# Rounded gate and up products in 20 of 24 expert steps, and layer 1's scan operands in PSUM

## The edit

Gate and up of steps 4 to 23 are computed from operands in a rounded float32 format: ScalarE copies the weights into it (whi), GpSimd subtracts to get the rest (wlo), and the normalized tokens are split in the same way (xsp). TensorE then adds three products, rest x high, high x high and high x rest, in place of one float32 product, 24 matmuls a step in place of 16. Steps 0 to 3 stay as they were. Step 4 is split just after layer 0's loop. Down runs three steps behind. Layer 1's decay, B and C stay in PSUM, one state in each of 16 steps, and VectorE, not GpSimd, multiplies by B and weighs the experts. The ternary rounding is two ScalarE passes in place of one of ScalarE and one of VectorE. Gate/up and down weights come in transfers of their own (512 and 256 KB), down's behind.

```diff
+NGU = 5
+NDW = 6
+NSP = 4
+NACT = 4
+LAG = 3
...
-TERNARY = {3: (0, 0), 5: (0, 1), 7: (0, 2), 9: (0, 3), 12: (1, 0), 15: (1, 1), 18: (1, 2), 21: (1, 3)}
+TERNARY = {5: (0, 0), 6: (0, 1), 7: (0, 2), 8: (0, 3), 10: (1, 0), 11: (1, 1), 12: (1, 2), 13: (1, 3),
+           17: (2, 0), 18: (2, 1), 19: (2, 2), 20: (2, 3)}
+FIRST = 4
+EARLY = 5
+SUMS = {4: 1, 14: 2}
+SUMED = {4: 0, 9: 1, 15: 2}
+STATE = {5 + k + k // 4: k for k in range(DS)}
+YACC = {s + NSP: k // 2 - 1 for s, k in STATE.items() if k % 2 and k > 1 and s + NSP < STEPS}
...
+        rawgu = sb("rawgu", [P, NGU, GUW])
+        rawd = sb("rawd", [P, NDW, DWW])
+        whi = sb("whi", [P, NSP, GUW], F32R)
+        wlo = sb("wlo", [P, NSP, GUW], F32R)
+        xsp = sb("xsp", [P, KD, 2, L], F32R)
+        act = work[:, 0:NACT]
...
+            for s in range(FIRST, NGU):
+                load_gate_up(s)
             load_ffn(0)
-            for s in range(STEPS):
-                load_step(s)
-                if s == 8:
-                    load_ffn(1)
-                if s == 17:
-                    sp.wait_ge(sm("wq_done"), 4)
-                    load_ffn(2)
+            for s in range(FIRST):
+                load_gate_up(s)
+            for s in range(NDW):
+                load_down(s)
+            load_ffn(1)
+            for s in range(NGU, STEPS):
+                load_gate_up(s)
+                if s - 4 >= NDW:
+                    load_down(s - 4)
+            for s in range(STEPS - 4, STEPS):
+                load_down(s)
...
+            def rest_of(s, parts=(0, 1)):
+                for i in parts:
+                    z = slice(i * GUW // 2, (i + 1) * GUW // 2)
+                    pool.wait_ge(sm("hi_done"), 2 * (s - FIRST) + i + 1)
+                    if s >= NSP + FIRST:
+                        pool.wait_ge(sm("gu_ready"), s - NSP + 1)
+                    pool.tensor_tensor(wlo[:, s % NSP, z], rawgu[:, s % NGU, z], whi[:, s % NSP, z].bitcast(F32), ALU.subtract
+                                       ).then_inc(sm("lo_done"), 1)
...
+            for s in range(EARLY, STEPS):
+                rest_of(s)
+                if s in YACC:
+                    yacc(YACC[s])
+            for m in range(len(YACC), NPAIR):
+                yacc(m)
...
+            def round_up(s, parts=(0, 1)):
+                act_e.wait_ge(sm(f"ld_gu{s % NGU}"), 16 * (s // NGU + 1))
+                if s >= NSP + FIRST:
+                    act_e.wait_ge(sm("gu_ready"), s - NSP + 1)
+                for i in parts:
+                    z = slice(i * GUW // 2, (i + 1) * GUW // 2)
+                    A(whi[:, s % NSP, z], rawgu[:, s % NGU, z], ACT.Copy).then_inc(sm("hi_done"), 1)
...
-            def signs(m, i):
+            def ternary(m, i):
                 z = slice(512 * i, 512 * (i + 1))
                 act_e.wait_ge(sm("wstat_ready"), m + 1)
-                A(wq[m][:, z], wst[m][:, z], ACT.Sign, bias=wstat[:, 1, m:m + 1]).then_inc(sm("sign_done"), 1)
+                link(A(wst[m][:, z], wst[m][:, z], ACT.Identity, scale=wstat[:, 1, m:m + 1], bias=rnd[:]))
+                A(wq[m][:, z], wst[m][:, z], ACT.Sign, bias=nrnd[:]).then_inc(sm("wq_done"), 1)
...
+                if EARLY <= s + NSP < STEPS:
+                    round_up(s + NSP)
+                if STATE.get(s + 1):
+                    exp_dA(1, STATE[s + 1])
+                if j == 2 and c + 2 < NCH:
+                    pick_experts(c + 2)
+                if s in TERNARY:
+                    ternary(*TERNARY[s])
+                    if TERNARY[s] == (0, 3):
+                        act_e.wait_ge(sm("wq_done"), 4)
+                        act_e.dma_start(wst[2], a["wffn"][2]).then_inc(sm("ld_wst2"), 16)
+                if s in SUMS:
+                    sum_abs(SUMS[s])
...
+            def spread_BC1(k):
+                if k:
+                    pe.wait_ge(sm("bmul1_done"), k)
+                if k and k % 2 == 0:
+                    pe.wait_ge(sm("cmul1"), k // 2)
+                if k % 2:
+                    for i in range(2):
+                        pe.matmul(PS[:, BB, L + i * OWN:L + (i + 1) * OWN], pickrow(DS + k - 1 + i), CS[1][:, L - OWN:], start=True, stop=True)
+                pe.matmul(PS[:, BB, 0:L], pickrow(k), CS[1][:], start=True, stop=True).then_inc(sm("bc1_spread"), 1)
...
+            def gate_up_plain(s):
+                pe.wait_ge(sm(f"ld_gu{s % NGU}"), 16 * (s // NGU + 1))
                 if s >= 2:
                     pe.wait_ge(sm("umul_done"), s - 1)
-                w4 = raw_of(s)[:, 0:GUW].rearrange("p (k g f) -> p k g f", k=KD, g=2)
-                for g in halves:
+                w4 = rawgu[:, s % NGU].rearrange("p (k g f) -> p k g f", k=KD, g=2)
+                for g in range(2):
                     for b in range(SB):
                         for k in range(KD):
                             ins = pe.matmul(PS[:, 2 * g + s % 2, b * L:(b + 1) * L], w4[:, k, g, b * P:(b + 1) * P], xT[:, k, :],
                                             start=(k == 0), stop=(k == KD - 1))
+                ins.then_inc(sm("gu_ready"), 1)
...
+            def gate_up(s, halves=(0, 1)):
+                if s == FIRST:
+                    pe.wait_ge(sm("xlo_ready"), 1)
+                pe.wait_ge(sm("lo_done"), 2 * (s - FIRST + 1))
+                pe.wait_ge(sm("umul_done"), s - 1)
+                h4, l4 = split_of(s)
+                for g in halves:
+                    for b in range(SB):
+                        to = PS[:, 2 * g + s % 2, b * L:(b + 1) * L]
+                        f = slice(b * P, (b + 1) * P)
+                        for k in range(KD):
+                            pe.matmul(to, l4[:, k, g, f], xsp[:, k, 0], start=(k == 0), stop=False)
+                            for i in range(2):
+                                ins = pe.matmul(to, h4[:, k, g, f], xsp[:, k, i], start=False, stop=(i == 1 and k == KD - 1))
...
+            gate_up_plain(3)
+            for s in range(LAG, STEPS + LAG):
                 c, j = divmod(s, CSTEPS)
-                if 2 < s < STEPS:
+                if LAG < s < STEPS:
                     gate_up(s)
-                down(s - 2)
-                if s < STEPS:
-                    if j == 2 and c + 1 < NPAIR:
-                        spread_BC1(c + 1)
-                    if s in (9, 21):
-                        pe.wait_ge(sm("combB_ready"), c + 1)
-                        sum_weights(1 + s // 21)
-                    if s == 11:
-                        pe.wait_ge(sm("wstat_ready"), 2)
-                    if j == 2 and c + 1 < NCH:
-                        spread_comb(c + 1)
+                if s in SUMED:
+                    sum_weights(SUMED[s])
+                if s == LAG + 1:
+                    spread_comb(1)
+                elif j == 0 and LAG < s < STEPS:
+                    spread_comb(c)
+                down(s - LAG)
+                if s + 1 in STATE:
+                    if STATE[s + 1] == 0:
+                        pe.wait_ge(sm("bc_ready1"), 1)
+                        pe.wait_ge(sm("xhi_ready"), 1)
+                    spread_BC1(STATE[s + 1])
...
+            split_bc(1)
...
+            def weigh(s):
+                c = s // CSTEPS
+                v.wait_ge(sm("umul_done"), s + 1)
+                v.wait_ge(sm("cb_ready"), c + 1)
+                av = act[:, s % NACT].rearrange("p (b t) -> p b t", b=SB)
+                v.tensor_tensor(av, av, PS[:, COMB, 0:L].unsqueeze(1).broadcast_to([P, SB, L]), ALU.mult
+                                ).then_inc(sm("wmul_done"), 1)
+            def bmul1(k):
+                n = DS + k
+                v.wait_ge(sm("bc1_spread"), k + 1)
+                v.wait_ge(sm("scan_done"), n - NB + 1)
+                v.tensor_tensor(dBu[:, n % NB], du[1], PS[:, BB, 0:L].unsqueeze(1).broadcast_to([P, NH, L]),
+                                ALU.mult).then_inc(sm("bmul1_done"), 1)
             def cmul1(m):
                 v.wait_ge(sm("scan_done"), DS + 2 * m + 2)
-                if m >= 1:
-                    v.wait_ge(sm("yacc1"), m)
+                v.wait_ge(sm("bc1_spread"), 2 * m + 2)
+                if m >= 2:
+                    v.wait_ge(sm("yacc1"), m - 1)
                 for i in range(2):
-                    c = C1s[:, m % 2, i:i + 1, :].broadcast_to([P, NH, OWN])
-                    ins = v.tensor_tensor(prod1[:, i], hs[:, i, :, L - OWN:], c, ALU.mult)
+                    c = PS[:, BB, L + i * OWN:L + (i + 1) * OWN].unsqueeze(1).broadcast_to([P, NH, OWN])
+                    ins = v.tensor_tensor(prod1[m % 2][:, i], hs[:, i, :, L - OWN:], c, ALU.mult)
...
-            def ternary(m, i):
-                z = slice(512 * i, 512 * (i + 1))
-                v.wait_ge(sm("sign_done"), 4 * m + i + 1)
-                v.scalar_tensor_tensor(out=wq[m][:, z], in0=wst[m][:, z], scalar=wstat[:, 1, m:m + 1], in1=wq[m][:, z],
-                                       op0=ALU.is_gt, op1=ALU.min).then_inc(sm("wq_done"), 1)
             route()
             gate(0)
```

(219 more changed lines are left out.)

56 lines of the change are left out of this document (13 added, 43 removed).

## What the kernel has to compute

```python
# state-space block (layers 0 and 1): 256 channels, 16 states, 256 tokens
state = state * exp(delta * A) + (delta * u) * B_t
y_t = einsum('bdn,bn->bd', state, C_t)          # then (y + D*u) * silu(z)

# expert layer: all 64 experts for all tokens, weighed by combine (top 8, normed)
def body(acc, ws):
    wgu, wd, we = ws
    gu = x @ wgu
    gate, up = jnp.split(gu, 2, axis=-1)
    act = jax.nn.silu(gate) * up
    out = act @ wd
    return (acc + we[:, None] * out, None)

# last block: Hadamard turn, 8-bit activations, ternary weights
scale = jnp.clip(jnp.mean(jnp.abs(w)), EPS)
q = jnp.clip(jnp.round(w / scale), -1.0, 1.0) * scale
```

## Where the time went without the edit

| what | value |
|---|---|
| time, median of 3 (lowest, highest) | 210.65 us (210.09, 211.95) |
| the profiled execution's own time; its span on the slowest core | 211.32 us; 209.3 us |
| spans of the 8 cores | 206.8 to 209.3 us |
| TensorE busy (PE) / weight loads (PEld) | 195.1 us (93%) / 162.3 us (78%) |
| VectorE (DVE) / ScalarE (ACT) / GpSimd (POOL) busy | 146.3 (70%) / 94.5 (45%) / 99.3 us (47%) |
| chain that ended last, by engine | PE 68%, DVE 11%, issue 6%, POOL 5%, DMA 4%, ACT 2% |
| granted clock of TensorE, mean of the core | 0.992 |

### Profiler output for the unedited kernel

One profiled execution on the slowest core, in us unless ns is written; L12 is line 12 of the kernel. 1 busy time (PEld: TensorE's weight loads), 2 busy tenths in 40 slices (PEclk: granted clock), 3 DMA queues, 4 the chain that ended last, 5 costly groups with the idle time before them and its releaser, 6 DMA issues.

```text
span 209.3 us, 2801 instructions; the slowest of 8 cores (206.8 to 209.3 us)
## 1 busy us (share of the span) xinstructions
PE 195.1 (93%) x1006; PEld 162.3 (78%) x1007; DVE 146.3 (70%) x237; ACT 94.5 (45%) x192; POOL 99.3 (47%) x81
## 2 busy tenths in 40 slices
PE   5789899878999999999999999999999999988894
PEld 5667675555988888888888888888888888866682
DVE  0469999996584894767487494484485478787883
ACT  4369888892226541354432342242236336531231
POOL 1034885741007756757656656656655656051300
PEclk9969999999999999999999999999999999999999
DMA  5999992000000674444444395444500000000000
GB/s 108 273 300 347 337 346 110 0 0 0 3 0 0 230 276 150 150 150 150 153 150 150 126 335 195 150 150 149 156 0 0 0 0 3 0 0 0 0 3 25
DMA packets 5069, 24.48 MB, mean 117 GB/s; under 512 B 824, under 2 KB 952, under 8 KB 4672
## 3 DMA queue, kind: packets, MB, share of 16 engines
q1 hardware_dynamic: 5056, 24.31, 34.7%
HBM read 24.18 MB, written 0.13 MB: 116 GB/s over the span
## 4 chain that ended last, share of the span: by engine, by line
PE 68%; DVE 11%; issue 6%; POOL 5%; DMA 4%; ACT 2%; POOLq 1%; SPq 0%; DVEq 0%; ACTq 0%
PE banks L724 40%; PE banks L739 20%; DMA pb<-in_pb 4%; POOL dBu L283 4%; DVE hs L924 2%; DVE prod L934 2%; PE banks L602 1%; PE banks L634 1%; POOL rstd L274 1%; DVE stats L866 1%; PE banks L840 1%; PE banks L748 1%; POOL taps L296 1%; POOLq L83 1%; PE banks L828 1%
## 5 line engine op out<-in xcount | busy, mean ns | idle before, releaser
L724 PE MATMUL banks<-zt,raw 128*128 128x256 f32 x384 | 87.1, 380 | 0.0
L724 PEld LDWEIGHTS banks<-zt,raw 128*128 128x128 f32 x384 | 72.1, 190 | 9.3
L319 POOL TENSOR_TENSOR work<-work 128x512 f32<-128x512 f32 x22 | 37.6, 1711 | 54.0 <-DVE work L1023 54.0
L283 POOL TENSOR_TENSOR dBu<-du,BCs 128x512 f32<-128x512 f32 x30 | 41.8, 1404 | 7.2 <-ACT BCs L386 7.2
L739 PE MATMUL banks<-raw,work 128*128 128x256 f32 x192 | 45.0, 379 | 0.0
L1022 DVE SCALAR_TENSOR_TENSOR work<-work,banks 128x512 f32<-128x512 f32 x24 | 16.5, 687 | 37.1 <-ACT work L505 37.1
L505 ACT ACTIVATE work<-banks 128x512 f32<-128x512 f32 x24 | 14.3, 596 | 60.9 <-PE banks L724 60.9
L739 PEld LDWEIGHTS banks<-raw,work 128*128 128x128 f32 x192 | 36.4, 190 | 5.0
L924 DVE TENSOR_TENSOR_SCAN hs<-dA,dBu 128x512 f32<-128x512 f32 x16 | 21.5, 1346 | 2.6 <-POOL dBu L283 2.6
L924 DVE TENSOR_TENSOR_SCAN hs<-banks,dBu 128x512 f32<-128x512 f32 x16 | 19.4, 1218 | 0.0
L645 PE MATMUL banks<-prod,pb 128*128 128x256 f32 x64 | 16.7, 385 | 1.5 <-DVE prod L934 1.3
(11 more groups left out here) (185 smaller groups left out, 188.2 us busy)
## 6 DMA issues: line engine op xcount, KB each, us to landing
raw<-in_experts SPq DMA_DIRECT2D x24, 768.0 KB, 5.3
stage<-in_wffn SPq DMA_DIRECT2D x3, 1024.0 KB, 7.7
taps<-in_taps SPq DMA_DIRECT2D x1, 640.0 KB, 8.6
pb<-in_pb SPq DMA_DIRECT2D x1, 489.5 KB, 7.9
pb<-in_pb SPq DMA_DIRECT2D x1, 360.0 KB, 6.1
pa<-in_pa SPq DMA_DIRECT2D x1, 306.5 KB, 3.4
hadw<-in_pb SPq DMA_DIRECT2D x1, 256.0 KB, 9.2
out<-u SPq DMA_DIRECT2D x1, 128.0 KB, 1.7
```

What stands on the lines that cost most here:

```text
L283: pool.tensor_tensor(dBu[:, n % NB], du[ly], Bs[:, m % 2, k % 2:k % 2 + 1, :].broadcast_to([P, NH, L]), ALU.mult).then_inc(sm("bmul_done"), 1)
L319: pool.tensor_tensor(av, av, combB[:, c % 2:c % 2 + 1, :].broadcast_to([P, SB, L]), ALU.mult).then_inc(sm("wmul_done"), 1)
L724: ins = pe.matmul(PS[:, 2 * g + s % 2, b * L:(b + 1) * L], w4[:, k, g, b * P:(b + 1) * P], xT[:, k, :], start=(k == 0), stop=(k == KD - 1))
```

## Forecast, written ahead of the run

TensorE was taken to bound the expert steps; 24 x 0.12 = 2.88 us in place of 3.45 saves 0.57 us a step, 11.4 us over 20 steps, less 0.8 us for stalls: 200.0 us predicted, range 196.5 to 206.5 us.

## On the chip

Faster: a run takes 5.9% less time than it did.

The kernel after takes 198.88 us (median of 4 runs, 197.67 to 201.75) against 210.99 us for the kernel before, measured beside it: ratio 0.9406, 95% interval 0.9321 to 0.9492. The ratio leaves out the slow run of 201.75 us; the other three of the kernel after have a median of 198.02 us. The forecast was 200.0 us with a range of 196.5 to 206.5 us. The profiled spans are 195.2 to 196.2 us on the 8 cores, 206.8 to 209.3 us before.

The account below looks back on a forecast made before the run.

Parts of the forecast that it names:

- TensorE alone bounds the expert steps: Expert stretch, about 54.6 to 183.8 us: TensorE runs without a gap, 3.45 us gate and up plus 1.73 us down per step.
- a rounded product costs 0.12 us: Gate and up of 20 steps: 24 rounded products take 2.88 us, saving 0.57 us a step, 11.4 us in all.
- the other engines fit under a step of 4.85 us: Expert steps: VectorE 20.7 us plus 1.5 of handovers against 24.2 per five steps; ScalarE 4.4 us, GpSimd 3.5 us a step.
- The 0.8 us allowed for stalls: Expert steps: TensorE stays the bound with little room, so 0.8 us is allowed in the forecast time.
- The strongest way to lose: Expert steps: tanh waits behind rounding and ternary passes, step 5.6 us, kernel about 215 us; slower by over 1% given 0.07.
- The early rounding and the tail: Before the expert loop ScalarE has idle time for the early rounding; at the end three queued downs cover the last gate.

## Afterwards

### Why the prediction was right: TensorE's chain shortened by what the matmuls saved

The cause of the measured outcome is the matmul count times its pace. With everything else of the change kept and the 24 rounded products of a step replaced by 16 full-precision ones of the rounded weights, the kernel took 209.98 us, 0.9976 (0.9946 to 1.0007) of the kernel before; with the rounded ones it took 198.88 us, 0.9406 (0.9321 to 0.9492) of it.

- **That TensorE alone bounds the expert steps.** Right. Its chain had no gap before, and TensorE was busy for 90.00 of 90 us in the middle of the expert steps both before and after. From the first expert product to the sum after the last (the expert stretch) it took 129.1 us before, 128.95 us with full products in the new arrangement, and 117.4 us with rounded ones.
- **That a rounded product costs 0.12 us.** Right, and the step that carried the forecast. It was taken from the pace of starts of the only such matmuls in the kernel before, the Hadamard ones (six starts in 0.6 us), and not from their listed 283 ns, which overlap. Those starts were given to 0.1 us, so that five intervals in 0.5 to 0.7 us allow 0.10 to 0.14 us each, a saving of 2 to 21 us; that 0.12 us held to the hundredth is in part luck. After the change a step's 24 took 0.12 us each in the chain, again listed with 282 to 295 ns on average. The sum said 20 x (3.45 - 24 x 0.12) = 11.4 us; the expert stretch lost 11.7. The Trainium skill, FP8 and Floating Point Precision, TensorE Precision Notes, says that true FP32 takes four passes through the array. An estimate by that rule alone, three rounded passes in place of four, would bring a step's 3.45 us to 2.59 us; the trace shows 2.87 us (98.36 to 101.23 us), since the ratio of one full product to one rounded one is (3.45 / 16) / 0.12 = 1.8 and not 4. The measurement decides.
- **That the other engines fit under a step of 4.85 us.** Right; a step took 4.81 us on average and TensorE waited for nothing. But VectorE's room was sized too small: the forecast gave it 22.2 us for five steps, 4.4 us a step. With the third product of each group left out, so that TensorE no longer covered it, five steps took VectorE 19.5 us with its handovers, 3.9 us a step. The products with C took 417 ns each and not up to 687 (1.1 us), and the 1.5 us for handovers do not show: the listed durations alone add up to 19.6 us. On ScalarE one of the two ternary passes took 807 ns where at most 711 had been allowed; its fullest step still comes to 4.1 us, against 4.4.
- **The 0.8 us allowed for stalls.** Not needed: no wait of TensorE shows in the expert steps. The forecast lies 1.1 us above the measured 198.88 us. The 0.8 us and the 0.3 us by which the stretch shrank further add up to that, but the four runs spread over 4.1 us, so the match is not to be leaned on.
- **The strongest way to lose**, a tanh waiting behind roundings and ternary passes until a step takes 5.6 us, did not come about. Rounding two halves took 1.14 us, the longer ternary pass 0.81 us; a tanh that starts late only uses up slack, since the bank it frees is wanted two steps later.
- **The early rounding and the tail.** The first expert product came at 52.1 to 53.0 us on seven of the cores before and at 52.3 to 53.3 us after, so the early rounding cost at most some tenths. From the sum after the last down product to the end it took 25.5 us before and after: that the ternary passes left the tail is worth nothing.

What the rest of the change was for, the runs say only in part. The weighing put back on GpSimd gave 197.82 us, and layer 1's decay put back in SBUF 197.96 us: each alone could have stayed where it was. Whether both together, with the product by B and the ternary comparison also back in their old places, would still fit was not tried. By the lengths measured, GpSimd would then have 2.6 us of subtractions, 1.3 of weighing, 1.0 of products by B (1.3 in four steps of five) and 0.5 of y sums, 5.4 us against a step of 4.83: an estimate by which not everything could stay. The lag of three steps, the transfers in two parts and the ternary rounding on ScalarE alone were not taken back one by one.

### What to carry to other kernels

Where an engine has no gap in the chain of waits, a change of its instructions can be priced by count times pace, if the pace is read from the starts of the same form in a back-to-back run; the listed duration of an overlapping matmul (283 ns here) was 2.4 times its pace. Make sure that the helpers' busy time a step stays under the new step, and take helper moves one by one: here two of them changed nothing. For what comes next, look at one-off work in the middle of the steps: with 0.96 us less of matmuls a step TensorE and VectorE are level at 3.9 us, and TensorE's holes came where it wanted a product of VectorE or a one-off 1.9 us pass of ScalarE just then. Whether the holes close when these are made a step earlier was not tried.

### What was not expected of the hardware

- Loading the same weights a second time is no dearer than loading others: the two products with whi load it twice, at 190 ns listed each, and take 0.12 us each, the same as the product with wlo. What a product would take without a load of its own, no run here shows.
- The contention of a two-SBUF-input scan with GpSimd is milder here than the 2.3 us seen now and then before: 1306 ns on average, 1374 at most, because a scan overlaps a subtraction by 0.3 us at most. Where GpSimd's y sum ran beside such a scan, the y sum paid: 2.19 us, against 1.29 us beside a scan that reads its decay from PSUM. The Trainium skill, SBUF — State Buffer, Who interferes with whom, says that a VectorE instruction with two SBUF inputs contends with a GpSimd one that reads SBUF, and that one with at most one SBUF input, outside the modes that use both ports, doesn't. The trace agrees: with the decay in PSUM the scan took 1217 ns and the y sum beside it 1.29 us.
- A VectorE that is 95% busy (18.41 of 19.46 us, 27 instructions) cost TensorE only about 0.4 us in those five steps, by one late product with C. Back to back, its instructions took no longer than their listed durations.
